# Scaled FFN inputs of the first two tiles on GpSimd, between the arctanh chains of the second and third matrix

### What is the reference?

```python
def rmsnorm(x, g):
    return g * (x * rsqrt(mean(x * x, -1) + 1e-8))
def act_quant(x):
    scale = 127 / clip(max(abs(x), -1), 1e-4)
    return clip(round(x * scale), -128, 127) / scale
def ternary_quant(w):
    s = mean(abs(w))
    return round(tanh(w / (s + 1e-8))) * arctanh(s)
def linear_bit(x, w, g):
    return act_quant(rmsnorm(x, g)) @ ternary_quant(w).T
h = tok(x)                              # S4D kernel, 16 channels of 256 x 512
h = layernorm(h + attention(h))         # 16 heads of 32
h = layernorm(h + linear_bit(silu(linear_bit(h, w1, g1)) * linear_bit(h, w2, g2), w3, g3))
```

### What does the change do?

In channel 1, GpSimd's list is put in another order and gets four multiplications that VectorE had. The series of the second matrix comes before the inverse deviation of the norm; of the third matrix, one halving instead of two comes before the powers, and the third one comes after the last `context_low`, at the end of the block. `first_gains` (X times each gain, for two tiles) moves from VectorE to GpSimd, between the first halving of the third matrix and the powers, with a wait for the normalised X. VectorE no longer waits for its own normalised X there.

```diff
@@ gpsimd, it(c, cur, nxt, nn, prev)
                     if c == 1:
                         for _ in range(Arctanh.HALVINGS - 1):
                             front.arctanh.halve(pool, second)
+                        front.arctanh.series(pool, second)
                     if prev and cur:
                         norm.inverse_deviation(pool, c - 1)
                     if c == 1:
-                        front.arctanh.series(pool, second)
                         front.arctanh.start(pool, third)
-                        for _ in range(Arctanh.HALVINGS - 1):
-                            front.arctanh.halve(pool, third)
+                        front.arctanh.halve(pool, third)
+                        for t in range(TT):
+                            front.first_gains(pool, t, t)
                         front.power(pool, 0)
                         front.power(pool, 1)
...
                     if cur:
                         context_low(3)
+                    if c == 1:
+                        front.arctanh.halve(pool, third)
                 run(pool, it)
@@ vector, it(c, cur, nxt, nn, prev)
                     if prev and cur:
                         norm.normalise(dve, c - 1)
-                        dve.wait_ge(norm.out, TT * c)
                     if c == 1:
-                        for t in range(TT):
-                            front.first_gains(dve, t, t)
-
                         weights.round(dve, 2, 0)
                         for t in range(TT):
                             front.largest(dve, t)
@@ class Front
-    def first_gains(self, dve, t, T):
-
-        dve.wait_ge(self.K["f_gains"], 2 * 16)
-        self.gains(dve, 0, t, T)
+    def first_gains(self, pool, t, T):
+
+        pool.wait_ge(self.K["f_gains"], 2 * 16)
+        pool.wait_ge(self.norm.out, t + 1)
+        self.gains(pool, 0, t, T)
```

### Where does the old version spend its time?

How to read it: one execution, slowest core, us unless ns; L and a number is a source line. 1 busy time by engine, 2 the same in 40 slices (tenths; PEclk the granted TensorE clock), 3 DMA queues, 4 the chain that set the end, 5 groups by cost and what they waited for, 6 DMA issues and landing times. The chain is left out here.

```text
span 271.4 us, 5445 instructions; the slowest of 8 cores (265.3 to 271.4 us)
## 1 busy us (share of the span) xinstructions
PE 185.4 (68%) x2062; PEld 98.5 (36%) x2062; DVE 216.7 (80%) x368; ACT 184.2 (68%) x260; POOL 183.0 (67%) x329
## 2 busy tenths in 40 slices
PE   0198139453534979869948999539578867979881
PEld 0143107332423325445413655315234324444440
DVE  4799997996892785888896957999478879798983
ACT  2797677589772287976956669277456599787730
POOL 3688997999992118676759987678853686673600
PEclk9998657799575779999995699956979999999998
DMA  6997431723697077400006576000000000000011
GB/s 117 306 343 253 179 137 47 144 92 77 118 303 275 10 219 267 156 2 0 0 2 217 144 261 222 10 0 2 1 2 0 0 1 2 0 13 30 0 52 66
DMA packets 8666, 27.62 MB, mean 102 GB/s; under 512 B 1712, under 2 KB 1712, under 8 KB 7472
## 3 DMA queue, kind: packets, MB, share of 16 engines
q1 hardware_dynamic: 8640, 27.27, 32.1%
HBM read 23.86 MB, written 1.05 MB: 92 GB/s over the span
## 5 line engine op out<-in xcount | busy, mean ns | idle before, releaser
L188 ACT ACTIVATE slot<-slot,w_inv 128x2048 f32<-128x2048 f32 x12 | 23.5, 1995 | 17.4 <-DVE w_inv L183 9.1
L2016 PE MATMUL ps<-w,wi_hi 128*128 128x512 f16 x128 | 29.2, 379 | 4.1 <-ACT f_gate L2055 1.3
L639 PE MATMUL ps<-w 128*32 128x32 f32 x512 | 13.9, 227 | 23.2 <-DVE w L903 8.6
L1959 POOL TENSOR_TENSOR f_u3b<-f_vb,wi_hi 128x512 f32<-128x512 f32 x15 | 19.2, 1290 | 9.7 <-ACT f_q3b L2036 5.2
L639 PEld LDWEIGHTS ps<-w 128*32 128x32 f32 x512 | 12.5, 139 | 27.2 <-DVE w L903 16.1
L351 PE MATMUL ps<-wi_hi,xT_hi 128*128 128x512 f16 x48 | 19.7, 411 | 2.3 <-DVE xT_lo L398 2.0
L352 PE MATMUL ps<-wi_lo,xT_hi 128*128 128x512 f16 x48 | 19.9, 414 | 0.0
L1391 ACT ACTIVATE PT<-ps 128x1024 f32<-128x1024 f32 x16 | 15.5, 1021 | 6.4 <-PE ps L1300 6.4
L2016 PEld LDWEIGHTS ps<-w,wi_hi 128*128 128x128 f16 x128 | 12.0, 98 | 19.7 <-ACT wi_hi L1691 2.7
L1496 DVE TENSOR_REDUCE mneg<-ps 128x4 f16<-128x1024 f32 x16 | 18.8, 1213 | 0.2 <-PE ps L1239 0.2
L1507 DVE RECIPROCAL cf<-ps 128x256 f32<-128x256 f32 x8 | 14.0, 1752 | 4.3 <-PE ps L1289 2.3
(11 more groups left out here) (310 smaller groups left out, 627.4 us busy)
## 6 DMA issues: line engine op xcount, KB each, us to landing
slot<-L_ffn_w SPq DMA_DIRECT2D x12, 1024.0 KB, 6.9
w_chunk<-L_ffn_w SPq DMA_DIRECT2D x8, 512.0 KB, 5.6
slot<-L_attn_W_in SPq DMA_DIRECT2D x4, 768.0 KB, 10.9
f_re<-w SPq DMA_DIRECT2D x4, 288.0 KB, 2.5
f_im<-w SPq DMA_DIRECT2D x4, 288.0 KB, 2.9
slot<-L_attn_W_out SPq DMA_DIRECT2D x1, 1024.0 KB, 15.9
wi_hi<-L_ffn_g SPq DMA_DIRECT2D x1, 1024.0 KB, 6.9
out<-X SPq DMA_DIRECT2D x4, 256.0 KB, 2.0
```

What stands on the lines that cost most here:

```text
L188: act.activation(self.piece(i), self.piece(i), ACT.Tanh, scale=self.inv[:, w:w + 1]).then_inc(self.squashed, 1)
L639: ins = pe.matmul(ps[QUADRANT * e:QUADRANT * (e + 1), bank, col + lo:col + NY * NB], r1[:, b, hh].rearrange("p u v -> p (u v)"), src[:, hh ...
L1959: pool.tensor_tensor(u3[:, cols], v[:, cols], g3[:, cols], ALU.mult).then_inc(K["f_u3"], 1)
L2016: ins = pe.matmul(ps[:, 2 * i + j % 2, :], qT[:, t, i, k, :], wT[:, k, 512 * j:512 * j + 512], start=(k == 0), stop=(k == KD - 1))
```

### What were the times without the change?

| what | value |
|---|---|
| time, median of 3 | 272.08 us (271.93 to 274.97) |
| profiled execution, its own time | 273.21 us |
| its span on the slowest core | 271.4 us |
| VectorE busy | 216.7 us (80%) |
| TensorE busy | 185.4 us (68%) |
| ScalarE busy | 184.2 us (68%) |
| GpSimd busy | 183.0 us (67%) |

### What did the forecast say?

The prediction took VectorE's 3.44 us wait for GpSimd's powers and the barrier ending the attention block as bounds. 272.08 + 4.1 (later barrier) + 0.5 (TensorE restart) = 276.7 us, range 274.8 to 278.6.

### Did it help?

Change in run time: +2.1%.

The changed kernel takes 279.38 us (median of 4 runs, 277.97 to 279.99) against 272.0 us beside it (median of 4). The ratio of the runs is 1.0211, 95% interval 1.0162 to 1.0259, so about 5.7 us on 272.0 us: slower beyond doubt, by 1.6 to 2.6%. The two medians by themselves lie 7.4 us apart, 2.7%. Every ratio in this document is of undisturbed executions alone. The profiled execution took 279.16 us, its slowest core 277.3 us instead of 271.4 us, so 5.9 us more.

What follows compares the result with a forecast made beforehand.

Steps and rivals of the forecast that it cites:

- the multiplied inputs come near 192 us: GpSimd ahead of the powers: one halving (4.87 us) out, four multiplications (5.06 us) in, 1 to 2 us returned; inputs ready near 192.
- VectorE's wait only moves ahead of the maxima: VectorE before the scales: the 3.44 us wait for the powers moves ahead of maxima and context, so nothing is won.
- The 1 to 2 us that the new order was to return on GpSimd: GpSimd ahead of the powers: starting the series without the variance wait, and fewer clashes with VectorE, return 1 to 2 us.
- the end of the block is where most is lost: Attention block's closing barrier: GpSimd, with its last halving, arrives about 4.1 us later than ScalarE did before (208.02).
- The halving itself: GpSimd at the block's end, after the last low part: 4.87 us, plus some 0.8 us lost to VectorE's roundings.
- The slip of the scales: VectorE's scales begin near 195.2 instead of 194.05; the stage slips by 0 to 1.5 us, about 0.7 used.
- reach the barrier near 212.1: GpSimd at the block's end: slip, last halving and rounding loss bring it there near 212.1, against ScalarE's 208.02 before.
- The restart of TensorE: After the barrier: TensorE, idle for about 4.1 us, may restart at a lower granted clock, costing 0.5 us more.
- The way to the other side: Rival at the block's end: others are not held for GpSimd, the 3.44 us wait falls away, 268.6 us; no separate chance.

### Why was the prediction right, and where a term was short?

The main cause. Take the stage from the start of the normalisation of X, from which the FFN's first inputs are made, to the first VectorE instruction of the FFN. VectorE's scales, by which the inputs are quantised, need results of GpSimd, and at the end of the attention block all engines wait for the last one at a common barrier. Before the change VectorE already stood still for 3.44 us ahead of the scales, for inverse roots that GpSimd made too late. The change gives GpSimd 5.02 us more (the four multiplications, 2.53 + 2.49 us) to take 2.58 us from VectorE. With GpSimd's list in its new order but the multiplications left on VectorE, the kernel took 0.999 times the time before and the stage 26.6 to 27.2 us (27.4 to 27.6 before). With the multiplications on GpSimd as well, which is the change, it took 1.0211 times the time and the stage 31.8 us on six cores and 33.0 us on two. The place of the last halving only chooses where the extra work is paid. With it back ahead of the multiplications the kernel took 1.0184 times the time before and the stage 32.5 to 33.1 us, and VectorE paid by waiting 11.49 us for the inputs. With it at the end of the block, as in the change, it ends 213.46 us into the profile and the FFN starts at 213.96, so all engines pay at the barrier; with that halving left out the kernel took 1.0014 times the time before.

Point by point:

- That the multiplied inputs come near 192 us and VectorE's wait only moves ahead of the maxima (the largest value of each row): right. They were ready at 192.20; the wait of 3.44 us went, and 6.69 and 1.17 us came. The 1 to 2 us that the new order was to return on GpSimd were 1.3 us: the first halving ended 6.20 us after the start of X instead of 7.54 us. A slip of reading changed nothing: VectorE's old wait ended with the first of the two inverse roots and not with both, as the scales began at 194.05 and the second root ended at 194.46.
- That the end of the block is where most is lost, since GpSimd's last halving arrives after ScalarE: right. ScalarE ended at 209.90, GpSimd at 213.46, and leaving that halving out took 4.1 us off the stage on most cores (31.8 to 27.7). The halving itself was put at 4.87 us and 0.8 us lost beside VectorE's roundings; it took 5.87 us.
- The slip of the scales, given as 0 to 1.5 us, 1.15 us by its own two times (195.2 against 194.05), and then put into the sum as about 0.7 us, near the middle of that range: this is the term that was mis-sized. The scales slipped by 1.63 us, and the attention's last context (a group of its heads) on the slowest core by 1.86 us: its product ended at 205.96 in the changed kernel and at 204.07 before, with X starting 0.03 us later. So GpSimd, which was to reach the barrier near 212.1, reached it at 213.46.
- On six of the eight cores GpSimd did end 31.3 us after X began, which is 212.2 on the scale of the profile before. That was luck: there the matmuls of the last context ran at the higher clock, as shown below, and gave 1.2 us of the slip back, for which the prediction had no term.
- The restart of TensorE, put at 0.5 us: right in size. The FFN took 60.3 to 60.6 us instead of 60.0 to 60.1.
- The way to the other side, that the barrier does not hold the others for GpSimd and the 3.44 us are won whole: fallen. With the order changed alone VectorE did win 3.5 us, and the others then waited 4.88 us at the barrier.

So 276.7 us had the kind and the place right and was about 1 us short of 272.0 x 1.0211 = 277.7 us; the slowest core's span grew by 5.9 us, not by 4.6, and the slip is 1.2 us of that difference. The median itself, 279.38 us, lies above the range that was given, 274.8 to 278.6.

The 1.2 us between the two sorts of cores (33.0 and 31.8 us) go with the granted clock of TensorE in the last context. TensorE's timeline of core 0, one of the six, and of core 5, the slowest, both in the same execution of the changed kernel:

```profile
196.12 1.07 PE L1282 MATMUL ps<-PT,V 128*32 128x256 f32 x16 [0.82 <-DVE cf L1512]
196.98 1.07 PE L1287 MATMUL ps<-PT,w_ones 128*32 128x256 f32 x16
```

```profile
200.12 1.93 PE L1282 MATMUL ps<-PT,V 128*32 128x256 f32 x16 [1.10 <-DVE cf L1512]
201.80 1.82 PE L1287 MATMUL ps<-PT,w_ones 128*32 128x256 f32 x16
```

The same 32 matmuls end 1.93 us after their start on the one (196.98 + 1.07 - 196.12) and 3.50 us on the other. The busy times by stretch (columns: stretch, its length, busy time of PE, weight loads, DVE, ACT and POOL, the granted clock as a share of full speed, the DMA's share, GB/s) show the clock. Core 0 first, for this context, then core 5, for this context and for a stretch after the barrier:

```profile
196.12:198.05 1.93, 1.93 (x33) 1.17 (x34) 1.90 (x2) 1.93 (x2) 1.52 (x6) 1.00 0.03 8
```

```profile
200.10:203.60 3.50, 3.48 (x33) 1.62 (x34) 1.96 (x2) 3.50 (x5) 2.61 (x7) 0.54 0.03 7
213.90:222.90 9.00, 8.92 (x40) 3.86 (x40) 7.61 (x14) 5.33 (x10) 6.16 (x19) 0.83 0.00 0
```

Core 0 has the higher of the two clock levels, 2.4 GHz, for the whole context; core 5 has the lower, 1.2 GHz, for nearly all of it, and after the barrier a mixture of both. On the slowest core of the kernel before, these matmuls were at the lower level too:

```profile
198.26:201.72 3.46, 3.46 (x33) 1.61 (x34) 1.95 (x2) 3.46 (x5) 2.58 (x7) 0.54 0.02 5
```

So the two slowest cores compare like with like, and the whole slip of the scales comes through on core 5. Why six cores had the higher level in time and two had not stays open.

The first matmuls of the FFN pay for the idle barrier in the same way, on core 5:

```profile
213.98 5.09 PE L2016 MATMUL ps<-w,wi_hi 128*128 128x512 f16 x16 [4.63 <-PEq L1072]
```

After 4.63 us of idleness 16 matmuls take 5.09 us; after 0.86 us, in the kernel without the last halving, 3.61 us. The granted clock is 0.70 over the 5.09 us and 1.00 over the 3.61 us. The FFN as a whole is longer by only 0.3 us on this core. The Trainium skill, page "TensorE: Matmul & The Clock Gate", section "What's actually happening", says that the throttled state is the default and activity releases it; these two rows agree.

### What carries over to other kernels?

Before work is moved to an engine that has idle time, ask what the idle engines around it wait for: here VectorE's 3.44 us of waiting were GpSimd's own lateness, so the 5.02 us given to GpSimd came back at its next hand-overs, as 4.2 us or more on every core. Idle time just ahead of a common barrier is slack only up to the last arrival (2.29 us here: GpSimd ended at 205.73, ScalarE at 208.02), and what a longer chain put there (5.87 us here) takes beyond that is paid by all engines at once. Compare one stage on all cores from a common event, not only the slowest core's span: here it told the 4.2 to 4.4 us that every core pays in the stage from the 1.2 us that go with the granted clock.

### What was not expected of the hardware?

The four multiplications take 5.02 us on GpSimd, near the 5.06 us that were forecast, and 2.58 us on VectorE: 1.95 times. The Trainium skill, page "GPSIMD Engine Reference", section "Engine selection", calls GpSimd about twice as slow for elementwise work with two inputs; the trace agrees.

A GpSimd step on one value per partition can last as long as a VectorE instruction beside it. In the changed kernel, the timeline of GpSimd on the slowest core:

```profile
181.64 1.50 POOL L1850 TENSOR_SCALAR arctanh<-arctanh 128x1 f32<-128x1 f32 x1
```

The same step takes 0.22 us while VectorE stands idle (at 209.24). This one ends at 183.14, with VectorE's rounding of a matrix quarter (181.89 to 183.10). The first step of the last halving, 1.17 us long from 207.59, likewise ends with a rounding (205.88 to 208.71). The multiplications at 189.71, beside VectorE's maxima, were not stretched (2.49 us against 2.53 us alone). The Trainium skill, page "SBUF — State Buffer", section "Who interferes with whom", says that the two engines share a pair of ports, that a VectorE operation such as `tensor_scalar` in a two-port mode holds it for the whole instruction, and that `tensor_reduce` does not contend on trn2. The stretched and the unstretched rows agree; in which mode the rounding ran, no trace here shows.
